# A feed-forward stage ordered by token halves, with the second half's experts behind the next stage's first columns

## What was changed

The diff orders the first feed-forward by halves: half 0 goes through norm, low-rank products, gates, experts and add while half 1 follows. Half 1's transposes of the gated products and its experts move on TensorE into slot -5, behind the K and Q columns of the first item and ahead of its channel sums. Its add, centring, squares and scaling of the second norm follow: the squares on ScalarE in slot -5, the scaling on VectorE in slot -5 behind the normalizing of item 0. The eight matmuls of `keep_busy` go. Three PSUM banks are assigned anew.

```diff
--- before.py
+++ after.py
@@ -59,8 +59,8 @@
 Y_BANK = (None, 3, 3, 5, 7, 6)
 T_BANK, T5_BANK, DG_BANK, KT_BANK, VR_BANK, U_BANK, O_BANK, OT_BANK, WO_BANK, S_BANK, GT_BANK, Q_BANK, K_BANK, NN_BANK, V_BANK, F_BANK = 0, 6, 6, 6, 2, 2, 3, 4, 6, 3, 4, 1, 5, 6, 7, 2
 FRONT_BANKS = (0, 3, 4)
-TURN_BANKS = ((0, 2), (1, 3)), ((0, 2), FRONT_BANKS[0:2]), ((1, 2), (0, 4))
-LOW_BANKS = (4, 5), (3, 5)
+TURN_BANKS = ((0, 2), (4, 3)), ((0, 2), FRONT_BANKS[0:2]), ((1, 2), (0, 4))
+LOW_BANKS = (4, 6), (3, 5)
 HW_BANKS = (6, 7), (7, 6)
 NCK = NG * NCH
 PW = S // 2
@@ -589,20 +589,19 @@
 
             eng.preload_act_table_set(LN_EXP)
             eng.wait_ge(ident_ready, 1)
-            for k in range(2):
-                ln_scales(0, k)
-            for k in range(2):
-                ln_move(0, k)
+            ln_scales(0, 0)
+            ln_move(0, 0)
+            ln_scales(0, 1)
+            ffn_exponent(0, 0)
             eng.wait_ge(in_small, 16 * N_SMALL)
             link(eng.activation(negA[:, :], negA[:, :], ACT.Exp))
             link(eng.activation(negA[:, :], negA[:, :], ACT.Copy, scale=-1.0))
-            for k in range(2):
-                ffn_exponent(0, k)
-            for k in range(2):
-                ffn_move(0, k)
-            for k in range(2):
-                ln_scales(1, k)
+            ffn_move(0, 0)
+            ln_move(0, 1)
+            ln_scales(1, 0)
+            ffn_exponent(0, 1)
             ln_move(1, 0)
+            ffn_move(0, 1)
 
             def decay_low(h):
                 eng.wait_ge(low_done, 1 + 2 * h)
@@ -775,6 +774,8 @@
                     after(r_done, n1 + 1)
                     eng.activation(rs, bank[VR_BANK][:, :], ACT.Copy).then_inc(rs_ready, 1)
                 if 0 <= im5 < NCK:
+                    if im5 == 0:
+                        ln_scales(1, 1)
                     if im5 <= 4:
                         after(v_done, im5 + 1)
                     after(vs_ready, im5 - 4)
@@ -843,10 +844,6 @@
 
         @block.tensor
         def _(eng):
-            def keep_busy(count, to):
-                for _ in range(count):
-                    eng.matmul(bank[to][:, 0:UC], ones[:, :], id64[:, :], start=True, stop=True)
-
             def ln_turn(f, i):
                 eng.wait_ge(ln_ready, 2 * f + i + 1)
                 for kt in range(KT):
@@ -887,27 +884,25 @@
                         last.then_inc(f_out, 1)
 
             eng.wait_ge(ident_ready, 1)
-            for i in range(2):
-                ln_turn(0, i)
+            ln_turn(0, 0)
+            eng.wait_ge(in_ffn, 16 * N_FFN)
+            ln_turned(0, 0)
+            ffn_low(0, 0)
             eng.wait_ge(in_small, 16 * N_SMALL)
             nrow2 = TAPS * H + H + 1
             eng.transpose(bank[6][:, 0:P], rows1[:, :], ident[:, :])
             eng.transpose(bank[7][:, 0:nrow2], rows2[0:nrow2, :], ident[0:nrow2, 0:nrow2]).then_inc(rows_done, 1)
-            eng.wait_ge(in_ffn, 16 * N_FFN)
-            for i in range(2):
-                ln_turned(0, i)
-                ffn_low(0, i)
             ffn_base(0, 0)
             ffn_turn(0, 0)
+            ln_turn(0, 1)
+            ffn_experts(0, 0)
+            ln_turned(0, 1)
+            ffn_low(0, 1)
             ffn_base(0, 1)
-            ffn_experts(0, 0)
-            ffn_turn(0, 1)
-            ffn_experts(0, 1)
             eng.wait_ge(pool_free, 1)
-            keep_busy(8, 4)
             ln_turn(1, 0)
             ln_turned(1, 0)
-            eng.wait_ge(x_ready, 2)
+            eng.wait_ge(x_ready, 1)
 
             def low_rank(w, h, to):
                 for kt in range(KT):
@@ -1222,6 +1217,9 @@
                     after(queries_decayed4, n1 + 1)
                     level_products(q, 5).then_inc(level5_done, 1)
                 if 0 <= im5 < NCK:
+                    if im5 == 0:
+                        ffn_turn(0, 1)
+                        ffn_experts(0, 1)
                     after(q_squared, im5 + 1)
                     after(x_added, min(im5 - 7, NCK - 1))
                     channel_sums().then_inc(norm_done, 1)
@@ -1296,11 +1294,18 @@
                 ins.then_inc(dve_chain, 1)
                 eng.wait_ge(dve_chain, chain[0])
 
-            def ln_centre(f, k):
+            def ln_mean(f, k):
                 i = tiles_of(k)
                 link(eng.tensor_reduce(st[:, 0, i], x[:, i, :], AX.X, ALU.add))
                 link(eng.tensor_scalar(st[:, 1, i], st[:, 0, i], 1.0 / HID, None, ALU.mult))
+
+            def ln_subtract(f, k):
+                i = tiles_of(k)
                 eng.tensor_tensor(normed(f, k), x[:, i, :], spread(st[:, 1, i], HID), ALU.subtract).then_inc(ln_centred, 1)
+
+            def ln_centre(f, k):
+                ln_mean(f, k)
+                ln_subtract(f, k)
 
             def ln_scale(f, k):
                 i = tiles_of(k)
@@ -1365,11 +1370,15 @@
             eng.memset(psum[:, :, 0:UC], 0.0)
             for k in range(2):
                 eng.wait_ge(in_x[k], 16 * B)
-                ln_centre(0, k)
-            for k in range(2):
-                ln_scale(0, k)
-            for k in range(2):
-                ln_move(0, k)
+                ln_mean(0, k)
+                if k:
+                    ln_scale(0, 0)
+                ln_subtract(0, k)
+            ln_move(0, 0)
+            ln_scale(0, 1)
+            eng.wait_ge(in_ffn, 16 * N_FFN)
+            eng.wait_ge(pool_free, 1)
+            ffn_logits(0, 0)
             flat = chan[:, :, :].rearrange("p r h -> p (r h)")
             nrow2 = TAPS * H + H
             eng.wait_ge(rows_done, 1)
@@ -1378,18 +1387,16 @@
             eng.tensor_copy(rmsc[:, :], bank[7][:, nrow2:nrow2 + 1]).then_inc(chan_ready, 1)
             eng.wait_ge(chan_ready, 1)
             eng.tensor_scalar(clip[:, :], chan[:, DT, :], -1.0, SOFT_MAX, ALU.mult, ALU.add).then_inc(chan_ready, 1)
-            eng.wait_ge(in_ffn, 16 * N_FFN)
-            eng.wait_ge(pool_free, 1)
-            ffn_logits(0, 0)
             ffn_gates(0, 0)
+            ln_move(0, 1)
+            ffn_add(0, 0)
+            ln_centre(1, 0)
             ffn_logits(0, 1)
-            ffn_gates(0, 1)
-            for k in range(2):
-                ffn_add(0, k)
-                ln_centre(1, k)
             ln_scale(1, 0)
             ln_move(1, 0)
-            ln_scale(1, 1)
+            ffn_gates(0, 1)
+            ffn_add(0, 1)
+            ln_centre(1, 1)
 
             def beta_inverse():
                 eng.wait_ge(beta_exp, 1)
@@ -1527,6 +1534,8 @@
                 if 0 <= n0 < NCK:
                     keep_pairs(p, 4).then_inc(kept4, 1)
                 if 0 <= im5 < NCK:
+                    if im5 == 0:
+                        ln_scale(1, 1)
                     if im5 <= 5:
                         after(v_copied, im5 + 1)
                     after(history_in, im5 + 1)
```

## The program it belongs to

```python
def _layernorm(x, axis=-1, eps=1e-05):
    m = jnp.mean(x, axis=axis, keepdims=True)
    v = jnp.var(x, axis=axis, keepdims=True)
    return (x - m) / jnp.sqrt(v + eps)

def ffn(x):
    base_out = einsum('bsd,df->bsf', x, W_base) + b_base
    shared_out = einsum('bsr,rf->bsf', einsum('bsd,dr->bsr', x, A_s), B_s)
    gates = softmax(einsum('bsd,de->bse', x, W_router) + b_router)
    topk_w, topk_i = top_k(gates, 2)
    w_per_e = jnp.sum(topk_w[..., None] * one_hot(topk_i, 6), axis=2)
    hw = einsum('bsd,edr->bser', x, A_r) * w_per_e[..., None]
    return base_out + shared_out + einsum('bser,erf->bsf', hw, B_r)

def attn(h):
    q, k = l2norm(h @ Wq), l2norm(h @ Wk)        # by heads of 128
    q, k, v = (silu(causal_conv4(y, w)) for y, w in ((q, conv_q), (k, conv_k), (h @ Wv, conv_v)))
    beta = sigmoid(h @ Wb)
    g = -exp(A_log) * softplus(h @ Wfa @ Wfb + dt_bias)
    o = delta_rule(q, k, v, g, beta)             # state decays by exp(g), then is corrected, step by step
    return (rms_norm(o) * rms_scale * sigmoid(h @ Wga @ Wgb)) @ Wo

x = x + 0.5 * ffn(_layernorm(x))
x = x + attn(_layernorm(x))
x = x + 0.5 * ffn(_layernorm(x))
```

## The kernel as it stood

| what | value |
|---|---|
| median of 3 runs | 865.34 us (861.22 to 868.65) |
| the profiled execution | 863.03 us, span 861.0 us |
| mean granted TensorE clock | 0.98 of full speed |
| TensorE matmul busy | 790.3 us, 92% |
| VectorE busy | 754.5 us, 88% |
| ScalarE busy | 680.9 us, 79% |
| stretch 0 to 20 us: PE, DVE, ACT busy | 6.26, 12.63, 7.21 us |
| stretch 38 to 50 us: PE, DVE, ACT busy | 9.30, 2.94, 5.03 us |

### Profiler output for the unedited kernel

One profiled execution on the slowest core, in us unless ns is written; L12 is line 12 of the kernel. 1 busy time (PEld: TensorE's weight loads), 2 busy tenths in 40 slices (PEclk: granted clock), 3 DMA queues, 4 the chain that ended last, 5 costly groups with the idle time before them and its releaser, 6 DMA issues.

```text
span 861.0 us, 44394 instructions
## 1 busy us (share of the span) xinstructions
PE 790.3 (92%) x20010; PEld 545.7 (63%) x20010; DVE 754.5 (88%) x1553; ACT 680.9 (79%) x1780; POOL 164.6 (19%) x274
## 2 busy tenths in 40 slices
PE   3888669999999999999999999999999998898976
PEld 3634235667666766676766767667666666777764
DVE  6736589999999999899999999999999999878644
ACT  3255567999989989899899989999999899667741
POOL 8000011221211122121222211112222222111210
PEclk9999878999999999999999999999999999999999
DMA  6311222221100123111112222111111111000002
GB/s 152 98 37 37 71 66 62 62 62 41 41 21 25 61 62 98 61 41 41 41 41 61 62 64 85 51 41 41 41 39 36 37 29 38 16 16 5 4 2 49
DMA packets 33936, 41.68 MB, mean 48 GB/s; under 512 B 5266, under 2 KB 25044, under 8 KB 33748
## 3 DMA queue, kind: packets, MB, share of 16 engines
q1 hardware_dynamic: 33748, 38.85, 15.6%
HBM read 37.60 MB, written 1.25 MB: 45 GB/s over the span
## 4 chain that ended last, share of the span: by engine, by line
PE 70%; DVE 17%; ACT 8%; DMA 2%; issue 2%; SPq 0%; DVEq 0%
PE psum L941 17%; PE psum L1089 6%; PE psum L976 5%; DVE qkv L1407 5%; PE psum L1003 4%; PE psum L1021 4%; PE psum L1054 3%; PE psum L1067 3%; PE psum L1061 3%; PE psum L1040 3%; PE psum L951 3%; PE psum L947 2%; PE psum L1047 2%; PE psum L957 2%; PE psum L1073 2%
## 5 line engine op out<-in xcount | busy, mean ns | idle before, releaser
L1407 DVE SCALAR_TENSOR_TENSOR qkv<-pad,chan,qkv 128x512 f32<-128x512 f32 x288 | 215.3, 791 | 12.0 <-ACT qkv L659 9.3
L941 PE MATMUL psum<-hT,gw 128*128 128x512 f32 x384 | 196.8, 639 | 6.7 <-DVE pad L1404 5.4
L1457 DVE TENSOR_TENSOR kq<-kq,tot 128x512 f32<-128x512 f32 x160 | 120.5, 768 | 0.0
L941 PEld LDWEIGHTS psum<-hT,gw 128*128 128x128 f32 x384 | 68.8, 198 | 68.3 <-issue 64.2
L1472 DVE COPY_PREDICATED pairs<-masks,psum 128x256 f32<-128x256 uint8 x160 | 86.6, 544 | 7.1 <-PE psum L976 6.5
L506 POOL TENSOR_TENSOR inverse<-turned,corner 128x256 f32<-128x256 f32 x32 | 34.7, 1083 | 287.4 <-DVE turned L1424 287.4
L635 ACT ACT_TABLE_LOAD x58 | 74.4, 1283 | 3.9 <-DVE qkv L1407 2.8
L664 ACT ACTIVATE sdec<-state,gamma 128x128 f32<-128x128 f32 x232 | 70.9, 390 | 0.0
L1463 DVE TENSOR_TENSOR ks<-ks,tot 128x256 f32<-128x256 f32 x160 | 66.0, 412 | 5.1 <-PE psum L976 5.0
L1003 PE MATMUL psum<-natural,pairs 32*32 32x16 f32 x4096 | 61.3, 181 | 3.8 <-issue 2.0
L1089 PE MATMUL psum<-gwo,oT 128*128 128x256 f32 x256 | 63.6, 393 | 0.9 <-ACT oT L700 0.9
(11 more groups left out here) (178 smaller groups left out, 1743.5 us busy)
## 6 DMA issues: line engine op xcount, KB each, us to landing
rr<-norm_rows SPq DMA_DIRECT2D x32, 512.0 KB, 3.7
bb<-beta_rows SPq DMA_DIRECT2D x32, 256.0 KB, 4.4
gw<-in_L_attn_Wq SPq DMA_DIRECT2D x16, 128.0 KB, 2.4
gw<-in_L_attn_Wk SPq DMA_DIRECT2D x16, 128.0 KB, 2.5
gw<-in_L_attn_Wv SPq DMA_DIRECT2D x16, 128.0 KB, 2.3
gwo<-in_L_attn_Wo SPq DMA_DIRECT2D x4, 512.0 KB, 5.2
x<-in_L_attn_hidden_states SPq DMA_DIRECT2D x4, 256.0 KB, 4.8
gfb<-in_L_attn_Wfb SPq DMA_DIRECT2D x16, 64.0 KB, 2.7
```

The costliest lines, as they stand in the source:

```text
L941: last = eng.matmul(two(bank[to]), gw[:, t, kt, hh * D:(hh + 1) * D], two(hT[:, kt])[:, :, h * PW:(h + 1) * PW], start=(kt == 0), stop=(kt ...
L1407: return eng.scalar_tensor_tensor(out=piece(t, i), in0=pad[:, t, :, tap:tap + PW], scalar=tap_weight(t, tap, i), in1=piece(t, i), op0=ALU. ...
L1457: return eng.tensor_tensor(right, right, lower.rearrange("p (a n o) -> p a n o", a=1, o=1).broadcast_to((P, 2, HU // h, h)), ALU.mult)
```

## Measured

The edit cost 0.84% of the run time.

The changed kernel took 872.24 us, the median of 20 runs (862.37 to 878.24), against 863.36 us for the kernel before in 20 runs beside it. The ratio is 1.0084, with a 95% interval of 1.0062 to 1.0107: slower by some 7.3 us (0.0084 x 863.36); the medians lie 8.9 us apart. The ratios of this document leave out executions more than 1.5% above the fastest of the same kernel, and the profiled execution of the changed kernel, 877.64 us, is one of these, so it is read for the opening of the span and not for its length.

The account below looks back on a forecast made before the run. The prediction took latency, not an engine's throughput, to bound the kernel around the change. Its terms, -3.2 + 2.6 + 6.3 = 5.7 us, about 6.5 with some clock loss, gave 872 us, range 866 to 877.

Parts of the forecast that it names:

- The first columns start 3.2 us sooner: In the opening, the first item's columns were to start near 37.9 instead of 41.10, some 3.2 us sooner.
- the start of half 0's experts, put 1.7 us sooner: Half 0's experts, started at 28.73, no longer stand behind half 1's base product: about 1.7 us gained.
- that the second norm's scaling no longer stands behind half 1's add: Scaling ready at 36.37 but issued at 37.91, behind the other half's add and centring, was to come 1.5 us sooner.
- The experts ahead of the sums cost 2.6 us: Half 1's transposes, copy and experts between the first columns and their sums: about 2.6 us after the hidden square.
- Lost cover costs 6.3 us: Half 1's turn, low-rank product and decay columns leave the first load wait and follow both normalizings: about 6.3 us more.
- Some clock loss, 0.8 us: TensorE idles ahead of half 1's turn, which may cost clock; this raised the sum from 5.7 to about 6.5 us.
- The removed matmuls free nothing: The filling matmuls taken from the opening had only filled a wait, so removing them gains no time.
- Nothing later absorbs it: After the opening, the next slots repeat the same chain, so no later part was seen to absorb the delay.

## Review

### Why the prediction was right, and where its terms were off

The main cause of the slower time is lost cover: work that had run inside a wait now makes TensorE wait. In the kernel before, TensorE turned half 1 of the second norm and made the low-rank product and the first decay columns while the first item's norms went to memory and came back. The change puts half 1's scaling on VectorE behind the normalizing that waits for this very load, so that TensorE sits idle for 7.14 us and does that work after it. Moving that one scaling in the kernel before, with nothing else changed, cost 1.0075 (1.0038 to 1.0112), as much as the whole change, 1.0084 (1.0062 to 1.0107). Letting TensorE in the changed kernel turn the identity matrix there, without the wait, with all the rest of the change in place, gave 0.9983 (0.9945 to 1.0021); this leaves out the attention of half 1's tokens. How much of the loss is the length of the wait, and how much the clock afterwards and the removed matmuls, isn't settled.

The prediction, 872 us, was a sum of terms with opposite signs, and its steps fared thus:

- *The first columns start 3.2 us sooner.* They started 4.2 us sooner (36.91 against 41.10). The step that was off is the start of half 0's experts, put 1.7 us sooner: it came 2.9 us sooner (25.87 against 28.73). The other part, that the second norm's scaling no longer stands behind half 1's add, was right at 1.5 us: it is issued 0.03 us after ScalarE has written the root.
- *The experts ahead of the sums cost 2.6 us.* From the end of the first columns to the sums it is 3.05 us instead of 0.69, so 2.4 us.
- *Lost cover costs 6.3 us.* From the normalizing to the second item's columns it is 8.71 us (62.50 - 53.79) instead of 0.83, so 7.9 us. Of this, 1.9 us are clock: after its idle time TensorE took 1.97 us for the eight transposes that had taken 1.04, and 2.82 for the four products that had taken 1.88. At the full clock the term is 6.0 us; with the wait filled by matmuls that nothing reads it came to 6.1 (6.93 - 0.83).
- *Some clock loss, 0.8 us.* This was too small for the profiled execution: 1.9 us in the wait, and 1.25 us in the first columns (6.62 against 5.37). The latter isn't shown to come from the change: kernels with the opening of the changed one had 3.67 to 6.62 us there, kernels with the opening of the one before 3.67 to 5.37.
- *The removed matmuls free nothing.* That holds for the wait that they stood in: with only these removed from the kernel before, the turn behind them started at 39.24 us instead of 39.18. That leaving them out costs something had no term. It isn't settled: the ratio was 1.0030 (0.9989 to 1.0071), but the median rose from 863.79 to 870.38 us.
- *Nothing later absorbs it.* In the profiled execution the lag was 7.5 us at the second item's columns and 7.8 us at the thirtieth item's copy of the history. One trace doesn't show this as a rule: with that one scaling moved in the kernel before, the lag went from 9.0 us at the first copy to 2.8 at the seventh and 5.7 at the last.

The terms as measured: -4.19 + 1.25 + 2.36 + 0.17 (the store and the load) + 7.88 = 7.47 us at the second item's columns; the timed difference is some 7.3 us. The forecast total, 6.5 us, was near in part by luck: a gain taken 1.0 us too small and a clock loss taken 2.3 us too small (3.1 against 0.8) partly offset each other. That 872 us lies within 0.3 us of the median is luck too: the 6.5 us were added to 865.34 us, a median of three, where 20 runs gave 863.36.

The Trainium skill, in "TensorE: Matmul & The Clock Gate", section "HAM oscillation — how this bites in real kernels", says that a wait for data between bursts of matmuls sets TensorE's clock back, so that the next burst starts slow. The trace agrees in the wait itself: the transposes at about half their rate, and a granted clock of 0.73 from 56.3 to 63 us where it was 1.00. In that stretch the clock is the smaller part, 1.9 of 7.9 us. With the scaling moved in the kernel before and the wait that this opens filled by 14 matmuls that nothing reads, the turn ran at its full rate (1.09 us) and the kernel still took 1.0079 (1.0046 to 1.0112).

One thing stays open: the same 14 matmuls in the changed kernel brought it to 0.9985 (0.9959 to 1.0011), some 10 us less than without them, of which the rows of the wait explain 1.9. The granted clock over the span rose with them from 0.972 to 0.985, so for the changed kernel the clock isn't shown to be the smaller part of the whole loss.

### What to carry to other kernels

Before work is put later on one engine, look at what its consumer was hiding: here a chain of TensorE work of 4.6 us lay in the wait for a load, and it cost nothing as long as its input was ready early enough. An instruction queued behind a wait on the same engine takes on that wait, and so does what depends on it on another engine: here the scaling started at 55.00, behind the normalizing at 53.79, and TensorE's turn at 56.27. A start that comes 4 us sooner is worth nothing when the next wait in the chain grows by 8.

### What the runs showed of the hardware

Four kernels with the same instructions up to the first columns had these at different rates: 6.62 us in the changed kernel, 5.09 with its later wait filled by matmuls, 3.67 with the scaling put ahead of the normalizing, 3.67 with half 1's turn freed of its wait. Each had idle times of 1.9 and 0.83 us right before, but the traces differ earlier. The base product of half 0, ahead of the transposes at 24.4 us, ended at 22.95, 23.11, 23.68 and 24.37 us in this order of the kernels, and TensorE then waited 1.48, 1.31, 0.74 and under 0.1 us for these. So the slower columns came in the traces in which earlier work had ended sooner and left a longer wait, some 12 us before. Four traces show this order, not that the one causes the other, and the clock there can't be read from one trace.

Four more filling matmuls in the kernel before gained 0.7% (0.9898 to 0.9962), though only 1.7 us of it show in the first columns. The mean granted clock over the span was 0.982 instead of 0.979; where the rest of the gain arises was not found.
